# Part of the experts' subtraction from VectorE to GpSimd, between the sends

### What does this kernel compute?

```python
gate_out = jnp.einsum('bsd,ed->bse', x, Wg)
top_v, top_i = jax.lax.top_k(gate_out, K)          # E, K = 8, 2
probs = jax.nn.softmax(top_v, axis=-1)
for e in range(E):                                 # D = 128, H = 256
    w_e = jnp.sum(probs * (top_i == e), axis=-1)
    h1 = jnp.einsum('bsd,hd->bsh', x, W1[e])
    h2 = jnp.einsum('bsd,hd->bsh', x, W2[e])
    g = h1 * jax.nn.sigmoid(h1) * h2
    y = jnp.einsum('bsh,dh->bsd', g, W3[e])
    out = out + y * w_e[..., None]
```

### What was edited?

GpSimd computes the low parts of the second half (j = 1) of the inner activations, in two pieces of 128 x 128, one behind each of its two sends; VectorE computes the first half (j = 0). GpSimd's pieces belong to the tile three ahead of the one that it sends, and those of the first three tiles are done before the first send. `fall` and VectorE's reuse of the ring of `hidden` wait for a new semaphore, `half_lo`, too.

```diff
         def fall(n):
             first = firsts.pop(n)
             pe.wait_ge(hid_lo, n + 1)
+            pe.wait_ge(half_lo, T // S * (n + 1))
...
             if n >= RH:
                 dve.wait_ge(hid_lo, n - RH + 1)
+                dve.wait_ge(half_lo, T // S * (n - RH + 1))
...
         def hidden_low(n):
             dve.wait_ge(hid_hi, n + 1)
-            dve.tensor_tensor(hidden_l[:, n % RW], hidden[:, n % RH], hidden_h[:, n % RW], ALU.subtract).then_inc(hid_lo, 1)
+            dve.tensor_tensor(hidden_l[:, n % RW, 0], hidden[:, n % RH, 0], hidden_h[:, n % RW, 0], ALU.subtract).then_inc(hid_lo, 1)
...
     def gpsimd(pool):
-        def send(n):
-            pool.wait_ge(y_copied, n + 1)
-            pool.wait_ge(rows_in[n % RX], 16 * (n // RX + 1))
+        def hidden_low(n, r):
+            part = slice(S * r, S * r + S)
+            if r == 0:
+                pool.wait_ge(hid_hi, n + 1)
+            pool.tensor_tensor(hidden_l[:, n % RW, 1, part], hidden[:, n % RH, 1, part], hidden_h[:, n % RW, 1, part],
+                               ALU.subtract).then_inc(half_lo, 1)
+
+        def send(n, r):
+            if r == 0:
+                pool.wait_ge(y_copied, n + 1)
+                pool.wait_ge(rows_in[n % RX], 16 * (n // RX + 1))
+            pool.indirect_dma_start(w.outputs, bass.IndirectOffsetOnAxis(ap=rows[:, n % RX, r, 2 * D:2 * D + 2].bitcast(UINT32), axis=0),
+                                    y_rows[:, n % RY, r], None, bounds_check=2 * B * S - 1,
+                                    oob_is_err=False).then_inc(y_out[n % RY], 16)
+
+        for n in range(LAG):
             for r in range(T // S):
-                pool.indirect_dma_start(w.outputs, bass.IndirectOffsetOnAxis(ap=rows[:, n % RX, r, 2 * D:2 * D + 2].bitcast(UINT32), axis=0),
-                                        y_rows[:, n % RY, r], None, bounds_check=2 * B * S - 1,
-                                        oob_is_err=False).then_inc(y_out[n % RY], 16)
-
+                hidden_low(n, r)
         for n in range(TILES):
-            send(n)
+            for r in range(T // S):
+                send(n, r)
+                if n + LAG < TILES:
+                    hidden_low(n + LAG, r)
```

More of the change, by code:

```diff
@@ L2011, in experts @@
     both = w.ctx[:].rearrange("p (n c i) d -> p n c i d", n=RB, i=2)
-    (turned, x_ready, h_done, tanhed, halved, hid_in, hid_hi, hid_lo, y_done, y_copied, summed, finished) = (
+    (turned, x_ready, h_done, tanhed, halved, hid_in, hid_hi, hid_lo, y_done, y_copied, summed, finished, half_lo) = (
         m.sem(n) for n in ("turned", "x_ready", "h_done", "tanhed", "halved", "hid_in", "hid_hi", "hid_lo", "y_done", "y_copied", "summed",
-                           "finished"))
+                           "finished", "half_lo"))
     rows_in, y_out, both_in, stored = w.rows_in, w.y_out, w.both_in, w.stored
```

### What did one profiled run look like?

How to read it: one execution, slowest core, us unless ns; L and a number is a source line. 1 busy time by engine, 2 the same in 40 slices (tenths; PEclk the granted TensorE clock), 3 DMA queues, 4 the chain that set the end, 5 groups by cost and what they waited for, 6 DMA issues and landing times.

```text
span 1307.3 us, 36584 instructions
## 1 busy us (share of the span) xinstructions
PE 1037.7 (79%) x13489; PEld 820.7 (63%) x13489; DVE 886.7 (68%) x2498; ACT 877.2 (67%) x1832; POOL 867.2 (66%) x983
## 2 busy tenths in 40 slices
PE   1469899994887459999999999999999982477760
PEld 1445677772454238888887878878787862366650
DVE  5789788885886866666676667767666763455545
ACT  0559898992665548888887888878887872355540
POOL 1170699993666737668788878797887886255561
PEclk9959655556998579999999999999999995688885
DMA  9995000000122001111211323131122212222216
GB/s 219 255 284 123 8 16 15 17 16 5 36 43 53 1 1 27 33 31 30 51 30 39 51 33 61 31 64 30 43 47 37 57 32 61 74 65 71 72 37 193
DMA packets 181539, 78.15 MB, mean 60 GB/s; under 512 B 116137, under 2 KB 177620, under 8 KB 181371
## 3 DMA queue, kind: packets, MB, share of 16 engines
q1 hardware_dynamic: 161563, 61.71, 21.7%
q0 software_dynamic: 4544, 8.67, 2.2%
q10 hardware_dynamic: 15264, 5.51, 1.7%
HBM read 19.54 MB, written 30.47 MB: 38 GB/s over the span
## 4 chain that ended last, share of the span: by engine, by line
PE 45%; POOL 6%; DVE 4%; issue 3%; another core or an unknown queue 3%; ACT 2%; DMA 1%; SPq 0%; POOLq 0%; ACTq 0%; DVEq 0%
PE bank L1432 11%; PE bank L1478 6%; PE bank L1464 4%; PE bank L1460 4%; PE bank L2066 4%; PE bank L1461 4%; PE bank L1462 4%; PE bank L1504 3%; PE bank L1449 3%; PE bank L2079 2%; POOL tokens L1325 1%; DVE X L2163 1%; POOL attention_pl_l L1225 1%; POOL attention_pl_c L1225 1%
## 5 line engine op out<-in xcount | busy, mean ns | idle before, releaser
L1750 DVE TENSOR_REDUCE attention_negmax<-bank 128x2 f16<-128x410 f32 x256 | 137.8, 580 | 153.1 <-PE bank L1449 150.8
L1225 POOL TENSOR_TENSOR attention_pl_l<-attention_probs_l,attention_ph_l 128x512 f16<-128x512 f32 x128 | 148.4, 1159 | 89.6 <-ACT attention_ph_l L1607 87.7
L636 POOL TENSOR_TENSOR attention_probs_l<-attention_probs,attention_probs_h 77x512 f16<-77x512 f32 x128 | 145.4, 1152 | 52.8 <-ACT attention_probs_h L718 48.5
L1225 POOL TENSOR_TENSOR attention_pl_c<-attention_probs_c,attention_ph_c 77x512 f16<-77x512 f32 x128 | 147.8, 1154 | 0.0
L2185 POOL DMA_INDIRECT outputs<-layer_kv x78 | 81.5, 1045 | 77.9 <-issue 41.1
L1464 PEld LDWEIGHTS bank<-identh,attention_negmax 128*128 128x128 f16 (+1 forms) x1024 | 83.7, 107 | 56.3 <-issue 1.0
L1432 PE MATMUL bank<-layer_kv,ah 128*128 128x128 f16 x1024 | 108.4, 220 | 11.9 <-PEq L2298 11.8
L1478 PE MATMUL bank<-attention_vh_l,attention_ph_l 128*128 128x65 f16 x512 | 95.8, 195 | 17.9 <-POOL attention_pl_c L1225 17.9
L1432 PE MATMUL bank<-v1h,layer_kv 128*128 128x256 f16 (+1 forms) x512 | 105.8, 274 | 1.5 <-DVE attention_vl_c L1757 1.5
L1744 DVE SCALAR_TENSOR_TENSOR attention_tl<-bank,attention_th 128x512 f16<-128x512 f32 x128 | 87.8, 686 | 24.4 <-ACT attention_th L1598 24.3
L1607 ACT ACTIVATE attention_probs_l<-bank 128x512 f32<-128x512 f32 x128 | 76.3, 596 | 37.2 <-PE bank L1464 36.4
(11 more groups left out here) (381 smaller groups left out, 4117.7 us busy)
## 6 DMA issues: line engine op xcount, KB each, us to landing
tokens<-blank SPq DMA_DIRECT2D x1, 18360.0 KB, 71.0
layer_kv<-tokens SPq DMA_DIRECT2D x39, 136.0 KB
ctx<-outputs SPq DMA_DIRECT2D x8, 512.0 KB, 5.2
X<-in_x SPq DMA_DIRECT2D x4, 512.0 KB, 9.1
attention_pay<-attention_pay SPq DMA_DIRECT2D x8, 256.0 KB
out<-X ACTq DMA_DIRECT2D x8, 256.0 KB, 4.6
attention_turned_h<-attention_heads_h SPq DMA_TRANSPOSE x96, 2.2
attention_turned_l<-attention_heads_l SPq DMA_TRANSPOSE x96, 2.4
```

The costliest lines, as they stand in the source:

```text
L636: pool.tensor_tensor(probs_l[:, n % SLOTS], probs[:, n % 2], probs_h[:, n % SLOTS], ALU.subtract).then_inc(p_split, 1)
L1225: last = pool.tensor_tensor(low[:, g % 2], whole[:, g % 2], high[:, g % 2], ALU.subtract)
L1750: last = dve.tensor_reduce(negmax[:, g, 2 * i:2 * i + 2], score[i], AX.X, ALU.max, negate=True)
```

### How long did it take before?

| | before |
|---|---|
| time, median of 3 runs | 1308.15 us (1306.37 to 1309.2) |
| the profiled execution: time, span | 1308.99 us, 1307.3 us |
| TensorE matmul busy | 1037.7 us, 79% |
| VectorE busy | 886.7 us, 68% |
| ScalarE busy | 877.2 us, 67% |
| GpSimd busy | 867.2 us, 66% |
| expert stage, first row load landed to last send | 1129 to 1282 us |
| in it: GpSimd's 78 sends busy | 81.5 us, 1045 ns each |

### What was predicted before the run?

The prediction took TensorE's mid-tile stops to set the beat, with GpSimd becoming nearly the limit. About 2 us lost in the steady part and 2 us in the tail gave about +4 us: 1312 us, range 1305.5 to 1325.

### Faster or slower?

The kernel now needs 0.78% less time.

| | before | after |
|---|---|---|
| time, median | 1307.53 us (1305.45 to 1310.6, 10 runs) | 1297.62 us (1296.01 to 1298.59, 9 runs) |
| ratio, 95% interval | | 0.9922 (0.9911 to 0.9933) |
| profiled execution: time, span | 1308.99, 1307.3 us | 1298.97, 1297.2 us |
| GpSimd busy | 867.2 us | 901.3 us |
| VectorE busy | 886.7 us | 878.2 us |

The kernel became faster by 10 us, where a loss of 4 us was predicted. Nearly all of it lies in the steady part of the expert stage: the sixty sends (thirty tiles) from the fifth to the 65th took 11.01 us less.

What follows compares the result with a forecast made beforehand.

Steps and rivals of the forecast that it cites:

- the reading of the beat: Expert stage: six sends, then a 3.37 us pause; 11.13 us per three tiles, set by TensorE stopping mid-tile, not GpSimd.
- The way out that was named: Expert stage: spread-out sends disturb transfers behind TensorE's stops less; beat 0.4 us shorter, kernel 1304 us; chance of faster 0.15.
- VectorE's relief: Expert stage: halving VectorE's subtraction takes about 0.35 us a tile off an engine that waits anyway; worth nothing.
- GpSimd as the limit: Steady part: six subtractions, 3.2 us with start-up, fill the 3.37 us pause; 0 to 0.5 us lost per beat, 2 us in all.
- The tail: End of expert stage: added subtractions against 1.3 us of idle move the last sends back by about 2 us.

### Why was the prediction wrong?

**The main cause.** In the kernel before, GpSimd's sends came in unbroken runs of six, and in each run TensorE and ScalarE came almost to a stop until about 1 us after its last send. From 1151 to 1262 us, in ten runs, TensorE's waits came to 25.9 us; ScalarE waited 36.9 us with no releaser on the core that the profile names, in nine waits of up to 4.7 us. The change puts a subtraction of 0.448 us between the sends, and the stops are gone: the thirty tiles of the steady part took 100.10 us instead of 111.11. With a useless subtraction behind each send and nothing else of the change, they took 103.71 us and the kernel 0.9948 of before; with the same number of useless subtractions in groups of six behind every third tile, 111.07 us and 1.0015. So it is the place of the work between the sends that gains, not the work.

**The step that failed** was the reading of the beat. The prediction saw the beat (six sends, then a pause of 3.37 us in which GpSimd waits for ScalarE's copy) and concluded that it was not set by GpSimd but ahead of it, where TensorE stops in the middle of a tile. It then took beat and stops as given, put 3.2 us of new work into a pause of 3.37 us, and expected 0 to 0.5 us of loss in each beat. The order in time was read rightly, the cause not: the stop ahead of GpSimd was itself the work of the run of sends in front of it. Measured, three tiles take 10.0 us (100.10 / 10) and not 11.1 to 11.6.

**The way out that was named** (the spread-out sends disturb the transfers that TensorE's stops hang on less, 0.4 us in each beat) had the right sign. It was too small, the beat shortened by 1.1 us, and its reason was not borne out as far as the bytes go: with sends that moved 0.03 MB instead of 2.81 in 90 us, in as many packets, the stops stayed and the kernel took 1.0003 of before. The Trainium skill says on the page "DMA: Bandwidth & Descriptors", section "SWDGE vs HWDGE vs iDMA", that for a transfer issued from GpSimd a program on GpSimd computes the descriptors. The trace agrees in so far as a send that moves next to nothing still keeps GpSimd busy for 0.98 us.

**VectorE's relief is worth nothing**, as predicted: with VectorE's half of the change alone the kernel took 1.0017 of before (1.0004 to 1.0031).

**GpSimd as the limit**, as predicted, but cheaper. A piece was estimated at 0.43 us with 0.1 us of start-up. It took 0.448 us, and the idle time in front of the next send fell from 0.30 to 0.17 us, so that a send and a piece together took 1.67 us (100.10 / 60) against 1.29 us for a send inside a run. For six that is 2.3 us more, not 3.2. It is also what ends the gain: GpSimd now works without a pause, 3.34 us for a tile, while TensorE alone needs about 2.5 us (2.53 us in a stretch of the run with useless subtractions, in which it waited for nothing).

**The tail**, the last sends, where GpSimd has little idle time left, was foreseen at 2 us of loss; the 65th to the 78th send took 1.27 us longer. With 11.01 us from the steady part, 1.33 us from the first four sends and 0.6 us of later start, the last send began 10.47 us earlier; the median fell by 9.91 us.

**What stays open.** What ties GpSimd's sends to TensorE and ScalarE inside the chip is not shown. The Trainium skill, page "SBUF — State Buffer", section "SBUF: two separate sides", says that among the engines only GpSimd's and VectorE's shared ports contend and that TensorE and ScalarE never wait there for anyone. No run here contradicts it for those ports; but both did stop in each run of sends, TensorE for 2.6 us in the mean (25.9 us in ten), so the link is elsewhere, or there is more to it. The fetching of blocks of instructions doesn't keep step with the stops, either: in 90 us of before the instruction queue q8 has 7 packets, one in 12.9 us, and the stops come every 11.1 us; with plain transfers in place of the sends it has 7 in 60 us, and no stops. It was not tried whether a TensorE that works more slowly is stopped by unbroken sends as well, whether it is the making of the sends or the handling of their packets that does the harm, or where between two and four sends a run begins to do it.

### What carries over to other kernels?

Where an engine idles in a regular beat and the profile names no reason, look at what a neighbour does unbroken just before, and try idle work in that neighbour's stream before taking the beat as given. Many indirect sends from GpSimd in a row can cost time on TensorE and ScalarE, as they did here; try to spread them, or, if the addresses allow it, let another engine start plain transfers (with these in place of the sends, which left the rows in the wrong order, this kernel took 0.9609 of its time). Work given to an engine off the critical path is not only to be priced by the room that it has there, but also by what it separates.

### What did the runs show of the hardware that was not expected?

- Runs of six indirect sends by GpSimd, 1.29 us apart, went with stops of TensorE of mostly 2.5 to 3 us, in which matmuls came 0.7 to 1.4 us apart, and of ScalarE, which started 3.1 to 4.2 us behind its operands and 0.4 to 1.2 us after the run's last send had ended. With VectorE's half alone the runs were mostly of four, and it was mainly ScalarE that stopped; runs of one or two went with no stop.
- It doesn't matter how much the sends move (2.81 or 0.03 MB in 90 us, in 1550 or 1568 packets).
- A send's idle time in front was 0.30 us behind another send and 0.17 us behind a subtraction.
